# Pair 1's head parts are shared as pair 0's: queries by VectorE, keys by GpSimd and ScalarE

## The chip, the cores and the metric

The kernel runs on the 8 cores of one Trainium2 chip. Each core takes 8 of the 64 sequences, and no core waits for another. The metric is the device time of the slowest core in microseconds; less is better.

## What is computed

A tower of five layers over 64 sequences: a token layer (two dense layers with tanh, a square, two more, and a strided convolution over 375 inputs that leaves T = 188 tokens of D = 64 features), causal attention with 32 heads of 2, a mixture of 16 experts of which each token takes 2, attention with 8 heads of 8 in which each row keeps its 56 largest scores, and a feed-forward layer for the tokens that a router ranks first.

The change lies in the second attention (`_L1_attn_ref`), between the projection and the scores:

```python
q, k, v = (qkv[0], qkv[1], qkv[2])
q = _layernorm(q, q_gamma, q_beta)          # over the 8 features of a head
k = _layernorm(k, k_gamma, k_beta)
attn = jnp.einsum('bhnd,bhmd->bhnm', q, k) * scale
_, top_idx = jax.lax.top_k(attn, k_val)     # k_val = 56
...
attn = jax.nn.softmax(attn + mask, axis=-1)
```

## The kernel before

A core works on 4 pairs of sequences. The early layers run in 5 stages n: stages 0 and 1 are the two sequences of pair 0, one at a time, and stages 2, 3 and 4 are pairs 1, 2 and 3, both sequences together. All tiles of this part lie tokens on partitions: 94 partitions, 2 halves of a sequence.

Scores are made by bf16 matmuls to the accuracy of f32. So each normalised query and key is cut into three bf16 parts: cast it, subtract what was cast, cast the rest, subtract, cast again. The parts lie in `z1` (side 0 queries, side 1 keys) and are copied into up to three of 6 slots, which is what the widths 3, 2 and 1 times the data of the three casts are. TensorE then transposes `z1`, ScalarE copies the result to `qT1` and `kT1`, and TensorE makes the scores of 8 chunks.

For pair 0 (stages 0 and 1) the work is shared: `first_queries1` on VectorE does gain, shift, casts and subtractions of the queries (7 instructions), `first_gains1` and `first_rests1` on GpSimd do gain, shift and subtractions of the keys, and `first_keys1` on ScalarE casts the keys. For pairs 1 to 3, `gains1(i)` on GpSimd applies gain and shift to both sides in one instruction each (94x512), `parts1(i, r)` on ScalarE casts both sides in each of three rounds, and `rests1(i, r)` on GpSimd subtracts both sides after the first two rounds. `heads_T(i)` on TensorE waits for the last cast key (`k1_3`) and transposes.

Ahead of this, VectorE's `norm_heads(n)` normalises queries and keys; its last instruction writes the tile `c1` (which the profile calls hrg) or, for pair 0, `c1_first` (e_s). Behind it come the scores, VectorE's first maximum of each chunk (`max`), ScalarE's exponentials (`exps`), and VectorE's picks: 7 rounds that each find the 8 largest of a row and replace them. These are 39 instructions a chunk, 312 a pair, 1248 in all.

The order of each engine's queue is written out by hand (`PE_ORDER`, `ACT_ORDER`, `POOL_ORDER`, `DVE_ORDER`); an engine takes its queue strictly in order, and a wait at its head holds all that is behind it. In these lists `parts1:1.0` to `parts1:1.2` are ScalarE's casts for pair 1, `gains:1` and `rests:1` GpSimd's part, `heads:1` TensorE's transposes, `nh:2` the normalisation of stage 2, `yn:3` the attention output of stage 3, `h1:4` the added projection of stage 4, `a:2` the first attention of pair 2, `val:0` pair 0's weighted values, `un:0` and `kept:0` the exponentials and the difference that leave only kept weights. Picks have no place of their own: `fill()` puts as many of them as the next number of the list `FILLS` says ahead of most steps of VectorE's order and between the instructions of a step. By that list all 312 picks of pair 0 are issued before the last instruction of `nh:2`.

Of the kernel before, what the change touches and what calls it, by code (L numbers as in the profile page):

```python
# [16 lines left out]
ALU = mybir.AluOpType  # L17
# [8 lines left out]
T_IN, D = 375, 64  # L26
# [3 lines left out]
TP = T // 2  # L30
# [5 lines left out]
H1, HD1 = 8, 8  # L36
# [104 lines left out]
def ln_steps(x):  # L141
# [37 lines left out]
ACT_PARTS1 = ["q1_1", "k1_1", "q1_2", "k1_2", "q1_3", "k1_3"]  # L179
# [5 lines left out]
POOL_REST = ["g_gam", "g_bet", "rq1_1", "rk1_1", "rq1_2", "rk1_2"]  # L185
# [71 lines left out]
gexp:2 gT:2 x:2.0 x:2.1 tok:3.0 x:2.2 x:2.3 un:0.3 tok:3.1 x:2.4 x:2.5 tok:3.2 x:2.6 x:2.7 tok:3.3 x:2.8 x:2.9  # L257
un:0.4 tok:3.4 x:2.10 x:2.11 tok:3.5 x:2.12 ra:3 x:2.13 x:2.14 un:0.5 x:2.15 tok:3.12 a:2.0 tok:3.13 a:2.1 rb:3
moec:2 v1:0 a:2.2 a:2.3 val:0.2 parts:3.0 a:2.4 rd:2 val:0.3 a:2.5 a:2.6 val:0.4 un:0.6 rf:2 val:0.5 a:2.7 a:2.8
hn2T:2 val:0.6 a:2.9 hs:2 val:0.7 rg:2 a:2.10 a:2.11 val:0.8 un:0.7 a:2.12 val:0.9 parts1:1.0 a:2.13 val:0.10 a:2.14  # L260
parts1:1.1 val:0.11 a:2.15 parts1:1.2 val:0.12 y0T:3 heads:1 val:0.13 parts:3.1 yn0T:3 score:1.0 score:1.1 val:0.14
exps:1.0 rc:3 score:1.2 parts:3.2 score:1.3 exps:1.1 score:1.4 score:1.5 exps:1.2 exps:1.3 exps:1.4 score:1.6
exps:1.5 exps:1.6 score:1.7 val:0.15 rows:3.0 un:1.0 y1T:0 exps:1.7 rows:3.1 hn1T:3 rows:3.2 yn1T:0 rows:3.3 gexp:3
rows:3.4 rows:3.5 gT:3 rr:0 rows:3.6 v1:1 un:1.1 x:3.0 x:3.1 rows:3.7 x:3.2 h3T:0 v0:3 route:0 gelu0:0 x:3.3 x:3.4
# [18 lines left out]
x:0.11 x:0.12 x:0.13 x:0.14 x:0.15 h1b:1 x:1.0 x:1.1 x:1.2 x:1.3 x:1.4 x:1.5 x:1.6 x:1.7 x:1.8 x:1.9 x:1.10 x:1.11  # L283
fgains:0 x:1.12 x:1.13 sq:2 x:1.14 x:1.15 frests:0.0 frests:0.1 keep:0 fgains:1 frests:1.0 frests:1.1 kept:0.0 f1:2
f2:2 kept:0.1 h1b:2 kept:0.2 x:2.0 x:2.1 x:2.2 x:2.3 kept:0.3 x:2.4 x:2.5 x:2.6 x:2.7 x:2.8 x:2.9 kept:0.4 x:2.10
x:2.11 x:2.12 x:2.13 x:2.14 kept:0.5 x:2.15 sq:3 kept:0.6 gains:1 kept:0.7 rests:1.0 rests:1.1 f1:3 f2:3 h1b:3
kept:1.0 residual:0 keep:1 kept:1.1 x:3.0 x:3.1 order:0 x:3.2 x:3.3 x:3.4 x:3.5 kept:1.2 x:3.6 x:3.7 x:3.8 x:3.9 x:3.10 x:3.11
kept:1.3 x:3.12 x:3.13 x:3.14 x:3.15 kept:1.4 kept:1.5 gains:2 rests:2.0 kept:1.6 rests:2.1 h1b:4 kept:1.7 kept:2.0
x:4.0 x:4.1 x:4.2 x:4.3 x:4.4 x:4.5 x:4.6 x:4.7 kept:2.1 x:4.8 x:4.9 residual:1 keep:2 x:4.10 x:4.11 x:4.12 x:4.13 x:4.14
# [4 lines left out]
DVE_ORDER = """  # L294
nt:0 sc:0 lc:0.0 fk:0 lc:0.1 lc:0.2 frow:0.1 frow:0.3 frow:0.5 frow:0.7 nt:1 yn:0 sc:1 h1:0 lg:0 G:0 yn:1 h1:1 nt:2
lg:1 G:1 mx:0 nh:0 fq:0 sc:2 mx:1 max:0.0 max:0.1 nh:1 max:0.2 fq:1 max:0.3 max:0.4 max:0.5 max:0.6 max:0.7 yn:2
h1:2 lg:2 G:2 nt:3 sc:3 mx:2 nh:2 yn:3 max:1.0 h1:3 max:1.1 max:1.2 max:1.3 max:1.4 max:1.5 max:1.6 max:1.7 ba:0
lg:3 G:3 bn:0 mx:3 nh:3 yn:4 h1:4 max:2.0 max:2.1 max:2.2 max:2.3 lg:4 max:2.4 G:4 max:2.5 max:2.6 max:2.7 ba:1 bn:1
mx:4 nh:4 max:3.0 max:3.1 max:3.2 max:3.3 max:3.4 max:3.5 max:3.6 max:3.7 ba:2 bn:2 lk:0 ch:0.0 ch:0.1 ch:0.2 ch:0.3
ch:0.4 ch:0.5 ch:0.6 ch:0.7 ch:0.8 ch:0.9 ch:0.10 ch:0.11 ch:1.0 ch:1.1 ch:1.2 ch:1.3 ch:1.4 ch:1.5 ch:1.6 ch:1.7  # L300
# [19 lines left out]
]  # L320

CORE_SCALED = 4
# [7 lines left out]
def audio_tower(nc, dram, out):  # L330
    with ExitStack() as ctx:
        def sb(name, shape, dt=F32):
            return ctx.enter_context(nc.sbuf_tensor(name, shape, dt))
# [4 lines left out]
        def sem(name):  # L338
            return ctx.enter_context(nc.semaphore(name))
# [3 lines left out]
        for pack, (rows, members) in PACKS.items():  # L343
# [6 lines left out]
            for name, n in members:  # L350
# [32 lines left out]
        gam1 = sb("gam1", [TP, 2, P])  # L383
        bet1 = sb("bet1", [TP, 2, P])
# [9 lines left out]
        h1 = sb("h1", [TP, 4, D])  # L394
# [15 lines left out]
        hn2T = sb("hn2T", [P, T])  # L410
# [44 lines left out]
        c1_first, sq1_first = (e_s[0:TP, CHUNKS - 2 + n].rearrange("p t c -> p (t c)")[:, 0:512]  # L455
                               .rearrange("p (k n c) -> p k n c", k=2, n=4) for n in range(2))
# [34 lines left out]
        def bank(n):  # L491
            return ps_s[n // 2][:, n % 2, :]
# [19 lines left out]
        def rows_out(copy, i, f):  # L512
# [21 lines left out]
        act_p1, dve_p1, pool_p1 = (Steps(sem(e + "_first_parts1"), n) for e, n in  # L534
                                   (("act", ACT_PARTS1_FIRST), ("vector", DVE_PARTS1_FIRST), ("pool", POOL_PARTS1_FIRST)))
# [3 lines left out]
                      Steps(sem("pe_heads"), PE_HEADS, first=1), Steps(sem("pe_first_heads"), PE_HEADS_FIRST))  # L539
        act_f = Stages(Steps(sem("act_attend"), ACT_ATTEND), Steps(sem("act_middle"), ACT_MIDDLE),  # L540
                       Steps(sem("act_experts"), ACT_EXPERTS), Steps(sem("act_rest"), ACT_REST),
                       Steps(sem("act_parts1"), ACT_PARTS1, first=1),
                       Steps(sem("act_heads"), ACT_HEADS, first=1), Steps(sem("act_first_heads"), ACT_HEADS_FIRST))
        dve_f = Stages(Steps(sem("vector_middle"), DVE_MIDDLE), Steps(sem("vector_rest"), DVE_REST))
        pool_f = Stages(Steps(sem("pool_experts"), POOL_EXPERTS),
                        Steps(sem("pool_rest"), POOL_REST, first=1))
        pe_w, act_w = (Steps(sem(e + "_centred_weights"), ["turned", "centred"]) for e in ("pe", "act"))
        pe_s = Steps(sem("pe_scores"), PE_SCORE)
        act_s = Stages(Steps(sem("act_scores"), ACT_SCORE), Steps(sem("act_exps"), ACT_EXPS), Steps(sem("act_unkept"), ACT_UNKEPT))
# [29 lines left out]
        def centred1(n):  # L579

            return c1_first if n < 2 else c1

        def part_out1(copy, side, r, n):
            at = ((slice(0, 3), slice(3, 6, 2), slice(4, 5)), (slice(2, 5), slice(1, 6, 4), slice(0, 1)))[side][r]
            dst = z1[:, side, own(n)].rearrange("p n h s d -> p (n h) s d")[:, :, at, :]
            rows = len(places(n)) * H1
            src = centred1(n)[:, side, own(n)].rearrange("p n (h d) -> p (n h) d", d=HD1).unsqueeze(2).broadcast_to([TP, rows, 3 - r, HD1])
            return copy(dst, src)
# [28 lines left out]
        def _(pe):  # L617
# [354 lines left out]

            def heads_T(i):

                pe.wait_ge(*act_f.of("k1_3", i))
                for f in range(4):
                    side, u = f // 2, f % 2
                    for p in range(4):
                        for t in range(2):
                            c = T * p + TP * t  # L980
                            src = z1[:, side, 2 * t + u, 2 * p:2 * p + 2].rearrange("p h s d -> p (h s d)")
                            last = pe.transpose(bank(f)[:].bitcast(BF16)[:, c:c + TP], src, ident_b[0:TP, 0:TP])
                    last.then_inc(*pe_f.step(f"kqT{f}"))
# [547 lines left out]
        def _(pool):  # L1531
# [72 lines left out]
            def first_gains1(n):  # L1604

                pool.wait_ge(*dve_f.of("g_norm", n))
                x = c1_first[:, 1, own(n)]
                for what, w, op in (("g_gam", gam1, ALU.mult), ("g_bet", bet1, ALU.add)):
                    if what == "g_bet":
                        pool.wait_ge(*pool_p1.of("g_gam", n))  # L1610
                    pool.tensor_tensor(x, x, w[:, 1, 0:D].unsqueeze(1).broadcast_to([TP, 2, D]), op).then_inc(*pool_p1.step(what))

            def first_rests1(n, r):

                pool.wait_ge(*act_p1.of(f"k1_{r + 1}", n))
                x = c1_first[:, 1, own(n)].rearrange("p n (h d) -> p (n h) d", d=HD1)
                part1 = z1[:, 1, own(n)].rearrange("p n h s d -> p (n h) s d")[:, :, (2, 1)[r], :]
                pool.tensor_tensor(x, x, part1, ALU.subtract).then_inc(*pool_p1.step(f"rk1_{r + 1}"))

# [47 lines left out]
        def _(dve):  # L1667
# [19 lines left out]
            heads = lambda x: x.rearrange("p (h d) -> p h d", d=HD1)  # L1687
# [150 lines left out]
            def first_queries1(n):  # L1838

                dve.wait_ge(*dve_f.of("g_norm", n))  # L1840
                x = c1_first[:, 0, own(n)]
                dve.tensor_tensor(x, x, gam1[:, 0, 0:D].unsqueeze(1).broadcast_to([TP, 2, D]), ALU.mult).then_inc(*dve_p1.step("g_gam"))
                fill()
                dve.wait_ge(*dve_p1.of("g_gam", n))
                dve.tensor_tensor(x, x, bet1[:, 0, 0:D].unsqueeze(1).broadcast_to([TP, 2, D]), ALU.add).then_inc(*dve_p1.step("g_bet"))
                x = x.rearrange("p n (h d) -> p (n h) d", d=HD1)
                for r in range(3):
                    fill()
                    dve.wait_ge(*dve_p1.of(("g_bet", "rq1_1", "rq1_2")[r], n))
                    part_out1(dve.tensor_copy, 0, r, n).then_inc(*dve_p1.step(f"q1_{r + 1}"))  # L1850
                    if r < 2:
                        fill()
                        dve.wait_ge(*dve_p1.of(f"q1_{r + 1}", n))
                        part1 = z1[:, 0, own(n)].rearrange("p n h s d -> p (n h) s d")[:, :, (0, 3)[r], :]
                        dve.tensor_tensor(x, x, part1, ALU.subtract).then_inc(*dve_p1.step(f"rq1_{r + 1}"))
# [337 lines left out]
```

## Time and profile before

| what | before |
|---|---|
| median of 3 runs | 667.25 us (666.22 to 668.02) |
| the profiled execution | 668.37 us |
| its span, on the slowest core | 666.8 us (the cores: 661.4 to 666.8) |
| VectorE busy | 517.5 us, 78% |
| TensorE busy | 463.1 us, 69% |
| ScalarE busy | 435.6 us, 65% |
| GpSimd busy | 162.1 us, 24% |

Busy shares are means over the whole span. In the profile PE is TensorE, DVE VectorE, ACT ScalarE and POOL GpSimd; L2020 is line 2020 of the kernel; the lines 2015 and 2020 are the picks, 2003 the first maximum. An idle time in square brackets stands before an instruction with the engine that ended it. Times in an order of time are counted from the first instruction.

### The profile page before, as it was taken

The numbers are of one execution on the slowest core, as the hardware profiler recorded it, in microseconds if no ns is written. First come the engines' busy times: TensorE is split into PE (matmuls) and PEld (weight loads), VectorE is DVE, ScalarE is ACT, GpSimd is POOL, SyncE is SP. The second block draws the span as 40 slices with busy tenths as digits, with TensorE's granted clock in tenths as the row PEclk, the third lists the DMA queues.
The fourth block names the chain that finished last, engine by engine and source line by source line (L and its number), as shares of the span: only waits on it lengthen the run. The fifth ranks groups of instructions, "written<-read, shape, count | busy, mean of one in ns | idle before, by whom it ended". The sixth has DMA issues, their size and how long they took to land.

```text
span 666.8 us, 14721 instructions; the slowest of 8 cores (661.4 to 666.8 us)
## 1 busy us (share of the span) xinstructions
PE 463.1 (69%) x3709; PEld 273.3 (41%) x3709; DVE 517.5 (78%) x2505; ACT 435.6 (65%) x1196; POOL 162.1 (24%) x196
## 2 busy tenths in 40 slices
PE   4569977998945889883698997497676475533235
PEld 2335544654524435561453555243244243322122
DVE  5361223355999998818999999999999989999972
ACT  2356968789895688899779787976646833321221
POOL 7000005340122461150046314046113001110000
PEclk9999969699555798995569997688755555555555
DMA  6000000000000000000000000000000000000000
GB/s 196 32 2 1 2 1 1 2 2 2 2 0 2 2 1 2 3 1 2 0 2 0 3 3 1 2 1 1 0 2 0 2 0 1 0 0 1 1 18 6
DMA packets 1758, 5.11 MB, mean 8 GB/s; under 512 B 162, under 2 KB 1038, under 8 KB 1548
## 3 DMA queue, kind: packets, MB, share of 16 engines
q1 hardware_dynamic: 1676, 4.18, 2.0%
q8 instruction: 31, 0.51, 0.3%
q14 instruction: 51, 0.42, 0.2%
HBM read 3.80 MB, written 0.39 MB: 6 GB/s over the span
## 4 chain that ended last, share of the span: by engine, by line
PE 27%; DVE 23%; issue 22%; ACT 21%; POOL 3%; DMA 2%; ACTq 1%; DVEq 1%; SPq 0%; POOLq 0%
DVE w_s L2020 9%; DVE m L2015 7%; ACT e_s L1415 3%; PE ps_s L757 2%; PE ps_vx L1071 2%; PE ps_s L874 2%; ACT w_s L1405 2%; DMA pack_attn<-in_attn 2%; PE ps_y L785 2%; ACT squared L1495 2%; PE ps_s L766 1%; ACT w_s L1427 1%; ACT pt L1435 1%; ACT w_s L1402 1%; PE ps_y L891 1%
## 5 line engine op out<-in xcount | busy, mean ns | idle before, releaser
L2020 DVE MATCH_REPLACE8 w_s<-m,w_s 128x188 f32<-128x188 f32 x672 | 220.6, 337 | 0.0
L2015 DVE MAX8 m<-w_s 128x8 f32<-128x188 f32 x576 | 169.0, 341 | 0.3 <-DVE hn L2048 0.3
L1602 POOL TENSOR_TENSOR e_s<-e_s,w_s 128x564 f32<-128x564 f32 x31 | 42.8, 1380 | 209.0 <-ACT w_s L1427 209.0
L1597 POOL TENSOR_TENSOR hp<-hrg 128x376 f32<-128x376 f32 (+1 forms) x80 | 64.7, 825 | 55.4 <-ACT hrg L1337 45.8
L874 PE MATMUL ps_s<-hn1T,pack_up 128*128 128x376 f32 (+1 forms) x160 | 64.6, 495 | 8.6 <-ACT hrg L1337 7.2
L1299 ACT ACTIVATE e<-ps_s 128x752 f32<-128x752 f32 x64 | 51.4, 803 | 11.8 <-PE ps_y L789 7.9
L1435 ACT COPY pt<-ps_u 128x380 f32<-128x380 f32 x64 | 30.1, 471 | 41.5 <-PE ps_u L1059 41.1
L1057 PE MATMUL ps_u<-pack_tok,e_s 128*128 128x128 f32 x64 | 24.0, 375 | 47.7 <-POOL e_s L1602 29.3
L2020 DVE MATCH_VALUE_LOAD w_s<-m,w_s 128x8 f32 x672 | 52.6, 78 | 3.2 <-ACT e_s L1415 3.0
L1071 PE MATMUL ps_vx<-pt,vp 128*32 128x188 f32 (+2 forms) x384 | 38.7, 357 | 22.6 <-ACT pt L1435 22.6
L1335 ACT ACTIVATE hrg<-ps_s,pack_down 128x376 f32<-128x376 f32 (+1 forms) x80 | 41.8, 522 | 19.2 <-PE ps_s L875 18.6
L1427 ACT ACTIVATE w_s<-w_s,nmax 128x188 f32<-128x188 f32 x93 | 35.2, 446 | 17.9 <-DVE w_s L2020 17.8
L757 PE MATMUL ps_s<-hidden_keys,ident_b 128*128 128x496 bf16 x128 | 41.8, 411 | 7.2 <-ACT e L1300 5.9
L1071 PEld LDWEIGHTS ps_vx<-pt,vp 128*32 128x32 f32 x384 | 31.1, 142 | 33.5 <-issue 31.1
L1415 ACT ACTIVATE e_s<-w_s,nmax 128x188 f32<-128x188 f32 x96 | 36.3, 441 | 7.7 <-PE ps_u L1059 3.7
L874 PEld LDWEIGHTS ps_s<-hn1T,pack_up 128*128 128x128 f32 x160 | 28.8, 216 | 26.0 <-issue 24.7
L891 PE MATMUL ps_y<-hp,pack_down 128*64 128x376 f32 (+1 forms) x160 | 30.7, 461 | 9.5 <-POOL hp L1597 9.2
L1057 PEld LDWEIGHTS ps_u<-pack_tok,e_s 128*128 128x128 f32 x64 | 9.0, 141 | 60.8 <-issue 58.9
L2003 DVE MAX8 m<-w_s 128x8 f32<-128x188 f32 x96 | 27.4, 341 | 7.0 <-ACT w_s L1405 6.8
L1337 ACT COPY hrg<-ps_s 128x376 f32<-128x376 f32 (+1 forms) x80 | 32.7, 409 | 0.0
L785 PE MATMUL ps_y<-e,vp 128*32 128x188 f32 x448 | 31.6, 357 | 0.4 <-ACT e L1300 0.4
L766 PEld LDWEIGHTS ps_s<-qT,kT 15*128 15x128 bf16 x512 | 19.1, 97 | 30.4 <-issue 30.3
(375 smaller groups left out, 1002.8 us busy)
## 6 DMA issues: line engine op xcount, KB each, us to landing
pack_up<-in_up SPq DMA_DIRECT2D x1, 1160.5 KB, 12.9
x_in<-in_x SPq DMA_DIRECT2D x4, 187.5 KB
pack_attn<-in_attn SPq DMA_DIRECT2D x1, 602.5 KB, 10.3
pack_down<-in_down SPq DMA_DIRECT2D x1, 585.5 KB, 14.1
out<-x_in SPq DMA_DIRECT2D x4, 94.0 KB
pack_tok<-in_tok SPq DMA_DIRECT2D x1, 322.0 KB, 4.1
pack_taps<-in_taps SPq DMA_DIRECT2D x1, 275.4 KB
hsum<-in_rows SPq DMA_DIRECT2D x1, 2.5 KB
```

What stands on the lines that cost most here:

```text
L757: pe.matmul(ps_s[n % 2][:, b, 0:2 * UNIT], ident_b[:], hidden_keys[:].unsqueeze(1).broadcast_to([P, 2, UNIT]), start=True, stop=False, ski ...
L785: pe.matmul(o[32 * c:32 * c + 32, T * u:T * u + T], vp0[0][:, u, w], e0[:, n % 2, c, 0:T], start=(m == 0), stop=False, skip_group_check=True)
L874: pe.matmul(bank(e % 2)[:, c], w1e[:, e, :], hn1T_room[:, c], start=True, stop=True)
L1071: last = pe.matmul(ps_v[32 * g:32 * g + 32, T * u + n0:T * u + n1], vp1[m][:, u, 32 * h:32 * h + 32], pt[m][:, at:at + n1 - n0], start=(j ...
L1299: act.activation(dst[:, :, :, 0:T], src[:, :, :, 0:T], ACT.Exp)
L1335: act.activation(hr[:, e % RING, c], bank(e % 2)[:, c], ACT.Relu, bias=b1e[:, e:e + 1])\
L1415: last = act.activation(e_s[:, k, t, :], w_s[:, k, t, :], ACT.Exp, bias=nmax[:, k, t:t + 1])
L1427: last = act.activation(w_s[:, k, t, :], w_s[:, k, t, :], ACT.Exp, bias=nmax[:, k, t:t + 1])
L1597: pool.tensor_tensor(hp[:, e % RING, c], hr[:, e % RING, c], hg[:, e % RING, c], ALU.mult).then_inc(*pool_f.step(f"hp{e}"))
L1602: pool.tensor_tensor(e_s[:, k], e_s[:, k], w_s[:, k], ALU.subtract).then_inc(*pool_t.step(f"kept{k}"))
L2015: dve.max(m8[:, k, t, :], w_s[:, k, t, :]).then_inc(*dve_t.step(f"k{k}r{r}m{t}"))
L2020: dve.match_replace(w_s[:, k, t, :], m8[:, k, t, :], w_s[:, k, t, :], NEG)\
```

## The change

Pair 1 takes pair 0's way. In `ACT_ORDER` the three `parts1:1` become `keys1:2`, in `POOL_ORDER` `gains:1` and the two `rests:1` become `fgains:2` and `frests:2`, all in the same places, and in `DVE_ORDER` `fq:2` is put right behind `nh:2`. The functions of pair 0 now take the tile of their stage and its full width, and the counters of the old steps start with pair 2. `heads_T(1)` waits for VectorE's last query part and ScalarE's last key part. `FILLS` gets 7 zeros for the new places of `fq:2`, and ten of its later numbers change: one pick more ahead of `yn:4` and of `h1:4` (21 and 9 instead of 20 and 8), two fewer (12 for 14) after `h1:4`'s centring, and shifts of one or two picks from `max:3.1` to the end. The sum of the list stays 1248.

```diff
-hn2T:2 val:0.6 a:2.9 hs:2 val:0.7 rg:2 a:2.10 a:2.11 val:0.8 un:0.7 a:2.12 val:0.9 parts1:1.0 a:2.13 val:0.10 a:2.14
-parts1:1.1 val:0.11 a:2.15 parts1:1.2 val:0.12 y0T:3 heads:1 val:0.13 parts:3.1 yn0T:3 score:1.0 score:1.1 val:0.14
+hn2T:2 val:0.6 a:2.9 hs:2 val:0.7 rg:2 a:2.10 a:2.11 val:0.8 un:0.7 a:2.12 val:0.9 keys1:2.0 a:2.13 val:0.10 a:2.14
+keys1:2.1 val:0.11 a:2.15 keys1:2.2 val:0.12 y0T:3 heads:1 val:0.13 parts:3.1 yn0T:3 score:1.0 score:1.1 val:0.14
...
-x:2.11 x:2.12 x:2.13 x:2.14 kept:0.5 x:2.15 sq:3 kept:0.6 gains:1 kept:0.7 rests:1.0 rests:1.1 f1:3 f2:3 h1b:3
+x:2.11 x:2.12 x:2.13 x:2.14 kept:0.5 x:2.15 sq:3 kept:0.6 fgains:2 kept:0.7 frests:2.0 frests:2.1 f1:3 f2:3 h1b:3
...
-h1:2 lg:2 G:2 nt:3 sc:3 mx:2 nh:2 yn:3 max:1.0 h1:3 max:1.1 max:1.2 max:1.3 max:1.4 max:1.5 max:1.6 max:1.7 ba:0
+h1:2 lg:2 G:2 nt:3 sc:3 mx:2 nh:2 fq:2 yn:3 max:1.0 h1:3 max:1.1 max:1.2 max:1.3 max:1.4 max:1.5 max:1.6 max:1.7 ba:0
...
             def heads_T(i):
 
-                pe.wait_ge(*act_f.of("k1_3", i))
+                if i == 1:
+                    pe.wait_ge(*dve_p1.of("q1_3", i + 1))
+                    pe.wait_ge(*act_p1.of("k1_3", i + 1))
+                else:
+                    pe.wait_ge(*act_f.of("k1_3", i))
...
             def first_gains1(n):
 
                 pool.wait_ge(*dve_f.of("g_norm", n))
-                x = c1_first[:, 1, own(n)]
+                x = centred1(n)[:, 1, own(n)]
...
             def first_queries1(n):
 
                 dve.wait_ge(*dve_f.of("g_norm", n))
-                x = c1_first[:, 0, own(n)]
+                x = centred1(n)[:, 0, own(n)]
...
```

## Rows read from the trace of the kernel before

**Rows 1.** The page: span, VectorE's slices, and the costliest group (busy, mean ns).

```profile
span 666.8 us, 14721 instructions; the slowest of 8 cores (661.4 to 666.8 us)
...
DVE  5361223355999998818999999999999989999972
...
L2020 DVE MATCH_REPLACE8 w_s<-m,w_s 128x188 f32<-128x188 f32 x672 | 220.6, 337 | 0.0
```

**Rows 2.** Busy time by stretch: stretch, length, PE, PEld, DVE, ACT, POOL, PE clock, DMA.

```profile
283.00:300.00 17.00, 14.81 (x234) 10.50 (x226) 1.93 (x5) 16.64 (x37) 9.16 (x13) 1.00 0.01 2
...
312.00:400.00 88.00, 71.92 (x646) 40.64 (x648) 85.61 (x448) 70.60 (x186) 26.09 (x28) 0.82 0.01 2
```

**Rows 3.** VectorE in order of time, 250 to 308 us: start, us, engine, line.

```profile
268.31 0.42 DVE L1972 TENSOR_TENSOR h<-yn,h 94x256 f32<-94x256 f32 x1
...
281.37 0.69 DVE L1997 TENSOR_TENSOR hrg<-ps_vx,n 94x512 f32<-94x512 f32 x1
294.84 0.95 DVE L1862 RECIPROCAL rec<-ps_vx 94x128 f32<-94x128 f32 x1 [12.78 <-PE ps_vx L1009]
...
299.45 0.87 DVE L2003 MAX8 m<-w_s 128x8 f32<-128x188 f32 x3 [3.13 <-ACT w_s L1405]
```

**Rows 4.** GpSimd in order of time, 262 to 310 us.

```profile
282.20 1.28 POOL L1624 TENSOR_TENSOR hrg<-hrg,gam 94x512 f32<-94x512 f32 x1 [10.29 <-DVE hrg L1997]
...
284.86 1.38 POOL L1602 TENSOR_TENSOR e_s<-e_s,w_s 128x564 f32<-128x564 f32 x1
287.06 1.29 POOL L1634 TENSOR_TENSOR hrg<-hrg,z 94x256 f32<-94x256 f32 x2 [0.82 <-ACT z L588]
...
293.05 0.73 POOL L1573 TENSOR_TENSOR e<-qk,zq 94x256 f32<-94x256 f32 x1 [1.20 <-PE ps_y L789]
```

**Rows 5.** ScalarE in order of time, 268 to 312 us.

```profile
285.33 1.58 ACT L588 CAST z<-hrg 94x768 bf16<-94x768 f32 x2
286.80 0.81 ACT L1299 ACTIVATE e<-ps_s 128x752 f32<-128x752 f32 x1
...
288.34 0.80 ACT L1299 ACTIVATE e<-ps_s 128x752 f32<-128x752 f32 x1
...
289.28 1.13 ACT L588 CAST z<-hrg 94x512 bf16<-94x512 f32 x2
290.31 0.47 ACT L1435 COPY pt<-ps_u 60x380 f32<-60x380 f32 x1
...
291.94 0.71 ACT L588 CAST z<-hrg 94x256 bf16<-94x256 f32 x2 [0.21 <-POOL hrg L1634]
```

**Rows 6.** Busy time by stretch, as in rows 2, before and after the heads.

```profile
285.60:292.80 7.20, 6.90 (x118) 4.79 (x119) 0.00 (x0) 6.87 (x15) 3.23 (x5) 1.00 0.01 2
...
292.80:302.40 9.60, 6.63 (x81) 4.75 (x79) 3.44 (x9) 9.38 (x24) 4.39 (x7) 1.00 0.00 0
```

**Rows 7.** TensorE in order of time, 268 to 312 us.

```profile
287.92 0.29 PE L789 MATMUL ps_y<-e,vp 128*32 128x60 f32 x8
...
289.79 0.27 PE L1059 MATMUL ps_u<-pack_tok,e_s 128*60 128x128 f32 x1
...
290.93 0.84 PE L1071 MATMUL ps_vx<-pt,vp 128*32 128x188 f32 x12 [0.30 <-ACT pt L1435]
...
292.80 1.50 PE L982 MATMUL ps_s<-ident_b,z 94*128 94x94 bf16 x32
```

**Rows 8.** VectorE in order of time, pair 0's queries, both halves.

```profile
142.12 1.64 DVE L588 CAST z<-e_s 94x384 bf16<-94x384 f32 x1
143.86 1.59 DVE L1855 TENSOR_TENSOR e_s<-e_s,z 94x128 f32<-94x128 f32 x1
...
175.37 0.34 DVE L588 CAST z<-e_s 94x384 bf16<-94x384 f32 x1
```

**Rows 9.** GpSimd in order of time, 139 to 149.5 us.

```profile
142.42 1.12 POOL L1597 TENSOR_TENSOR hp<-hrg 128x188 f32<-128x188 f32 x2
```

**Rows 10.** VectorE in order of time, 396 to 425 us: stage 4's added projection.

```profile
409.92 0.42 DVE L1880 TENSOR_TENSOR h<-ps_vx,h 94x256 f32<-94x256 f32 x1 [0.77 <-PE ps_vx L829]
```

More of the change, by code:

```diff
@@ L541, in audio_tower @@
                        Steps(sem("act_experts"), ACT_EXPERTS), Steps(sem("act_rest"), ACT_REST),
-                       Steps(sem("act_parts1"), ACT_PARTS1, first=1),
+                       Steps(sem("act_parts1"), ACT_PARTS1, first=2),
                        Steps(sem("act_heads"), ACT_HEADS, first=1), Steps(sem("act_first_heads"), ACT_HEADS_FIRST))
@@ L545, in audio_tower @@
         pool_f = Stages(Steps(sem("pool_experts"), POOL_EXPERTS),
-                        Steps(sem("pool_rest"), POOL_REST, first=1))
+                        Steps(sem("pool_rest"), POOL_REST, first=2))
         pe_w, act_w = (Steps(sem(e + "_centred_weights"), ["turned", "centred"]) for e in ("pe", "act"))
@@ L1610, in first_gains1 @@
                         pool.wait_ge(*pool_p1.of("g_gam", n))
-                    pool.tensor_tensor(x, x, w[:, 1, 0:D].unsqueeze(1).broadcast_to([TP, 2, D]), op).then_inc(*pool_p1.step(what))
+                    pool.tensor_tensor(x, x, w[:, 1, 0:D].unsqueeze(1).broadcast_to([TP, len(places(n)), D]), op).then_inc(*pool_p1.step(what))
             def first_rests1(n, r):
                 pool.wait_ge(*act_p1.of(f"k1_{r + 1}", n))
-                x = c1_first[:, 1, own(n)].rearrange("p n (h d) -> p (n h) d", d=HD1)
+                x = centred1(n)[:, 1, own(n)].rearrange("p n (h d) -> p (n h) d", d=HD1)
                 part1 = z1[:, 1, own(n)].rearrange("p n h s d -> p (n h) s d")[:, :, (2, 1)[r], :]
@@ L1840, in first_queries1 @@
                 dve.wait_ge(*dve_f.of("g_norm", n))
-                x = c1_first[:, 0, own(n)]
-                dve.tensor_tensor(x, x, gam1[:, 0, 0:D].unsqueeze(1).broadcast_to([TP, 2, D]), ALU.mult).then_inc(*dve_p1.step("g_gam"))
+                x = centred1(n)[:, 0, own(n)]
+                dve.tensor_tensor(x, x, gam1[:, 0, 0:D].unsqueeze(1).broadcast_to([TP, len(places(n)), D]), ALU.mult).then_inc(*dve_p1.step("g_gam"))
                 fill()
                 dve.wait_ge(*dve_p1.of("g_gam", n))
-                dve.tensor_tensor(x, x, bet1[:, 0, 0:D].unsqueeze(1).broadcast_to([TP, 2, D]), ALU.add).then_inc(*dve_p1.step("g_bet"))
+                dve.tensor_tensor(x, x, bet1[:, 0, 0:D].unsqueeze(1).broadcast_to([TP, len(places(n)), D]), ALU.add).then_inc(*dve_p1.step("g_bet"))
                 x = x.rearrange("p n (h d) -> p (n h) d", d=HD1)
```

8 rows, old and new, of the table FILLS are left out of this document.

## The prediction

> **What bounds the kernel now.** I read the slices of the page first, then the busy time by stretch, then the order of time on each engine around the one stretch that the change edits. The slices [rows 1] show VectorE at nine tenths from about 170 us nearly to the end, with one hole: the slice from 283 to 300 us stands at 1. The stretches [rows 2] say the same in numbers: 85.61 us busy of 88 between 312 and 400 us, 1.93 of 17 between 283 and 300. VectorE's top-k picks are the bound, pair after pair, and the hole is the passage from pair 0's last pick to pair 1's first. Whatever shortens the hole shortens the whole run; whatever doesn't is hidden or paid beside it.
>
> The hole in order of time [rows 3]: VectorE normalises pair 1's heads at 281.37 (0.69 us, so to 282.06), then sits idle 12.78 us for the transposed attention output of the next stage (pair 2), and 3.13 us more for pair 1's first scores at 299.45. It has nothing else to do, since the fill list has all 312 picks of pair 0 issued before that normalisation (I counted the list along the order, before and after: 312 both times).
>
> What lies between on the other engines: GpSimd applies gain and shift to queries and keys together (1.28 us each) and later subtracts the rounded parts, two by two, 1.29 us a pair [rows 4]; ScalarE casts queries and keys in three rounds of two, 1.58, 1.13 and 0.71 us, scattered among the exponentials of pair 2's attention and the copies of pair 0's turned weights [rows 5]; then TensorE transposes the heads at 292.80 [rows 7].
>
> **Which of these ends last before the transposes?** ScalarE looks like the bound: 16.64 us busy of 17 [rows 2]. But TensorE's queue is fixed, the heads stand behind pair 2's last attention step, and from 285.60 to 292.80 TensorE is busy 6.90 of 7.20 us [rows 6], at a granted clock of 1.00, the 2.4 GHz level, so no faster one is left to gain there. Two engines are full at once and feed each other; the change relieves one of them. That is what my forecast rests on. After the heads, from 292.80 to 302.40, ScalarE is busy 9.38 of 9.60 us and TensorE 6.63 [rows 6]; there ScalarE alone is the bound, and the change takes nothing out of that stretch.
>
> **The change, part by part.**
>
> *Queries to VectorE.* Seven instructions, on 94x256 elements and less. Four are tensor operations with two inputs: 0.42 us each, as an add of that size takes [rows 3], together 1.68. Three are casts; pair 0's first cast of half the size took 0.34 us undisturbed [rows 8], so at most 0.68 each, together 2.04. With 0.10 us between dependent instructions (the gap between the two slow ones in [rows 8]) six times, 4.3 us: from 282.1 the last query part is there at about 286.5. The idle time of 12.78 us covers it [rows 3], so I cost it at nothing on VectorE. Without that cover it would be 4.3 us straight onto the bound, and what is queued behind it on VectorE (the attention output of the next stage, then the first maximum) would be late by as much; that begins only if the seven ended after 294.84.
>
> *Keys on GpSimd.* Four instructions stay but at half the size. An operation of 94x256 takes 0.73 us there [rows 4], so gain and shift are over at about 283.8 instead of 284.9. ScalarE's first cast was not waiting for them: it began at 285.33, behind its own queue [rows 5]. The kept-weights step behind them moves forward by the same 1.1 us, and its reader comes after 296 us. Cost nothing, gain nothing.
>
> *Casts off ScalarE.* Three of six go: half of 1.58, 1.13 and 0.71 us [rows 5], 1.71 us of busy time. What becomes of it, step by step. The first round ends 0.74 us sooner (half of the 1.47 us from 285.33 to the next start at 286.80). Two steps later ScalarE's exponential at 288.34 follows TensorE's weighted sum, whose last matmul ends at 287.92 + 0.29 = 288.21 [rows 7]: 0.13 us is the handover, so this start doesn't move, and the 0.74 us turn into idle time. The second round at 289.28 ends 0.5 us sooner, but the copy behind it needs TensorE's transpose, which ends at 289.79 + 0.27 = 290.06 [rows 7] and isn't sooner, as TensorE had no gap up to there; with the same handover the copy begins at 290.19 instead of 290.31 [rows 5]. That is 0.12 us. TensorE's next sum, which had waited 0.30 us for that copy [rows 7], begins 0.12 us sooner, and so do the rest of its queue and the heads: 292.68 instead of 292.80. The third round (with its 0.21 us of waiting for GpSimd [rows 5], which goes too) lies beside that work and no longer ends last: one cast from 291.5, over before 292.
>
> *Bounds.* The stretch can't give more than TensorE's idle time in it, 0.30 us [rows 6], as long as TensorE's queue and durations stay. At the other end is nothing. I take 0.12, the value that comes from following the handovers.
>
> *The new wait.* TensorE now waits ahead of pair 1's transposes for VectorE's last query part (286.5) and ScalarE's last key part (about 292.0), both before it gets there at 292.68. Behind that wait are the transposes, the attention output of the next stage and all scores of pair 1, and VectorE waits for these.
>
> *Fill list.* A handful of entries move by one or two picks, around the attention output of stage 4 and around pair 3's first maxima; the total stays 1248. VectorE idled 0.77 us before it added that stage's projection [rows 10]; one more pick ahead of it falls into this gap, and two fewer come afterwards. A pick costs about 0.34 us [rows 1]. Bounds: 0.77 us gained if the gap was the only thing that counted, 0.34 lost if one pick is put in front of something that waits. The entry to pair 2 looks set by ScalarE and TensorE rather than by VectorE, so I take zero.
>
> *Sum.* The profiled execution took 668.37 us, 1.57 more than its span of 666.8 [rows 1]. Less 0.12 it is 668.25. Taken off the median, 667.25 becomes 667.1. A measurement of this kernel tells about 0.3% from no change, 2.0 us: this forecast is no change.
>
> **Where a rule and the rows are weighed.** Pair 0's same split shows what two engines on one tile can do: the cast on VectorE took 1.64 us and the subtraction behind it 1.59, while GpSimd had work beside them, from 142.42 on for the first [rows 8, 9]; undisturbed, the cast of the same size took 0.34 in the second half [rows 8]. So the split can stall VectorE by about 1.3 us an instruction. The Trainium skill, "SBUF — State Buffer", section "Who interferes with whom", says that a VectorE instruction with two SBUF inputs contends with a GpSimd instruction that reads SBUF and that the loser blocks for the whole instruction; by that rule nearly all of the new VectorE work is serialised with GpSimd's key work, against this change, and the rows just named agree for the cast and the subtraction.
>
> Here GpSimd's work before 292 us would be two gains, the kept step and two subtractions, 4 x 0.73 + 1.38 = 4.3 us [rows 4]. If all of it stalled VectorE, the queries were ready at 290.8, still ahead of 292.68. By the sum nothing changes; the opposite order is a rival.
>
> **Rivals.**
>
> 1. *ScalarE's relief passes on whole* (chance 0.09). If ScalarE, not TensorE, paces the stretch, all of the 1.71 us comes off: 665.5. For it: 16.64 of 17 us busy, and the chain through casts and GpSimd ends 0.15 us before the heads (291.94 + 0.71 = 292.65) [rows 2, 5]. Against: TensorE's 6.90 of 7.20 [rows 6]. With the fill list's 0.77 as well it would be 664.8, and only with both does it pass 0.3%.
>
> 2. *GpSimd loses the port* (chance 0.06), slower. VectorE's instructions go first and hold up GpSimd's gain and shift for as long as VectorE has work of its own, at most the 4.3 us above. ScalarE casts in order; its first key cast at 285.33 would then stand in front of pair 2's exponentials. The decision point: shift later than 285.33, i.e. more than 1.5 us after the 283.8 reckoned. If the keys' two operations wait for three of VectorE's (0.42 + 0.42 + 0.68) that is just reached, nothing lost; if all 4.3 us go in ahead of the shift, it ends at 288.1 and 2.8 us are lost, 670.0. The middle, 1.4 us, gives 668.5. Against it: in pair 0 it was VectorE that was stalled, and GpSimd's two operations beside it went through in 1.12 us [rows 8, 9].
>
> 3. *The fill list decides* (chance 0.05): one pick in front of a waiting step, 0.34 us, 667.5; within no change.
>
> **How the numbers follow.** The forecast, 667.1 with 666.2 to 668.1 of its own (the spread of the runs before, 666.22 to 668.02), has 0.80. The range reaches from just under rival 1's 665.5 to just over the middle of rival 2, 665.2 to 668.8. Faster by over 0.3% (below 665.25) takes the half of rival 1 that comes with the fill list's gap, and 0.01 of the forecast's scatter: 0.06. Slower (above 669.25) takes the bad half of rival 2, and as much scatter: 0.04. Within: 0.90.
>
> **What would show it.** In the changed profile: seven VectorE instructions between 282 and 287 us and an idle time before the next reciprocal of about 8 us rather than 12.78; GpSimd's gains at 0.73 us; ScalarE idle in places between 285 and 292, up to 1.7 us; and the time from the heads' normalisation to pair 1's first maximum, 299.45 - 281.37 = 18.1 us [rows 3], almost unchanged. If that distance shrinks by more than 0.5 us, TensorE was not the pace and I am wrong; if it grows, GpSimd's shift or the last query part came late. A changed time with that distance unchanged would point to the fill list.

## The result and the profile after

The changed kernel takes 671.11 us (median of 6 runs, 670.16 to 672.31), the kernel before on the same chip 667.63 us (6 runs, 665.27 to 669.3). The ratio is 1.0053 with an interval of 1.0035 to 1.0071: slower by half a per cent, where no change was forecast. The profiled execution took 670.3 us, 1.8 more than its span of 668.5.

The page of the changed kernel (here core 7 is the slowest; before it was core 5), beside [rows 1]:

```profile
span 668.5 us, 14731 instructions; the slowest of 8 cores (660.8 to 668.5 us)
...
PE 465.4 (70%) x3709; PEld 270.9 (41%) x3709; DVE 521.9 (78%) x2512; ACT 434.1 (65%) x1193; POOL 160.0 (24%) x194
...
DVE  5361222366999999849999978899999989999972
...
PEclk9999968999555999995599957679855555555555
```

In slice 18 (284 to 301 us) VectorE stands at 4 instead of 1. That isn't its new work, which is over at 283.06 us; on this core everything lies 4.7 us earlier, and the first maximum at 294.60 already falls into the slice. In slices 24 to 26 (384 to 435 us) it stands at 7, 8 and 8 where it had nines, and the granted clock of slice 24 is 5 where it was 9. These are two different places. First the hole, in order of time on VectorE (idle time in square brackets), beside [rows 3]:

```profile
276.71 0.69 DVE L2001 TENSOR_TENSOR hrg<-ps_vx,n 94x512 f32<-94x512 f32 x1
277.50 0.42 DVE L1846 TENSOR_TENSOR hrg<-hrg,gam 94x256 f32<-94x256 f32 x1
278.03 0.77 DVE L1849 TENSOR_TENSOR hrg<-hrg,bet 94x256 f32<-94x256 f32 x1
278.90 0.90 DVE L588 CAST z<-hrg 94x768 bf16<-94x768 f32 x1
279.91 1.42 DVE L1859 TENSOR_TENSOR hrg<-hrg,z 94x256 f32<-94x256 f32 x1
281.43 0.42 DVE L588 CAST z<-hrg 94x512 bf16<-94x512 f32 x1
281.96 0.71 DVE L1859 TENSOR_TENSOR hrg<-hrg,z 94x256 f32<-94x256 f32 x1
282.77 0.29 DVE L588 CAST z<-hrg 94x256 bf16<-94x256 f32 x1
289.98 0.95 DVE L1866 RECIPROCAL rec<-ps_vx 94x128 f32<-94x128 f32 x1 [6.92 <-PE ps_vx L1013]
...
294.60 0.87 DVE L2007 MAX8 m<-w_s 128x8 f32<-128x188 f32 x3 [3.13 <-ACT w_s L1409]
```

The seven query instructions stand where they were forecast and end 6.35 us after the normalisation's start (283.06 - 276.71). The idle time falls from 12.78 to 6.92 us, and from the normalisation to pair 1's first maximum it is 294.60 - 276.71 = 17.89 us instead of 18.08 [rows 3]. On all eight cores this distance is 17.85 to 17.89 us, and was 18.05 to 18.09. So the edited stretch gained 0.2 us, and the loss lies elsewhere.

It lies about 105 us further on, inside pair 3's first attention. TensorE's order of time there, before (core 5) and after (core 7):

```profile
387.39 0.58 PE L757 MATMUL ps_s<-hidden_keys,ident_b 128*128 128x496 bf16 x2 [1.08 <-ACT e L1300]
...
391.81 0.67 PE L937 MATMUL ps_vx<-hsum,ones 1*94 1x256 f32 x2
392.41 0.67 PE L938 MATMUL ps_vx<-pack_attn,hn2T 128*94 128x256 f32 x2
```

```profile
382.17 0.58 PE L757 MATMUL ps_s<-hidden_keys,ident_b 128*128 128x496 bf16 x2 [1.70 <-ACT e L1304]
...
388.87 1.16 PE L937 MATMUL ps_vx<-hsum,ones 1*94 1x256 f32 x2
389.95 1.17 PE L938 MATMUL ps_vx<-pack_attn,hn2T 128*94 128x256 f32 x2
```

A wait for ScalarE's exponentials was 1.08 us and is 1.70; a few steps behind it the same matmuls take 1.16 us instead of 0.67. The granted clock over stretches of 3, 4 and 5 us says why; they begin at the end of that wait before, and 0.5 us behind it after (columns: stretch, its length, busy time of PE, PEld, DVE, ACT and POOL, then PEclk, DMA share, GB/s; before first, then after):

```profile
core 5: us, PE busy (x) PEld busy (x) DVE busy (x) ACT busy (x) POOL busy (x), PEclk, DMA share, GB/s
387.37:390.37 3.00, 2.98 (x54) 1.80 (x55) 3.00 (x18) 2.57 (x7) 0.00 (x0) 1.00 0.00 0
390.37:394.37 4.00, 4.00 (x38) 1.99 (x37) 4.00 (x23) 2.76 (x7) 1.39 (x1) 1.00 0.02 4
394.37:399.37 5.00, 5.00 (x94) 3.34 (x93) 5.00 (x23) 4.08 (x10) 0.00 (x0) 1.00 0.01 2
```

```profile
core 7: us, PE busy (x) PEld busy (x) DVE busy (x) ACT busy (x) POOL busy (x), PEclk, DMA share, GB/s
...
382.71:385.71 3.00, 3.00 (x47) 1.66 (x50) 3.00 (x17) 2.57 (x8) 0.00 (x0) 0.63 0.00 0
385.71:389.71 4.00, 4.00 (x42) 2.08 (x34) 4.00 (x22) 2.03 (x5) 1.38 (x1) 0.50 0.00 0
389.71:394.71 5.00, 5.00 (x21) 2.01 (x24) 0.94 (x4) 0.99 (x3) 0.00 (x0) 0.50 0.01 3
```

TensorE goes on at the 1.2 GHz level (0.50) where it had stayed at 2.4 GHz (1.00). In the last of these stretches VectorE is busy 0.94 of 5 us, because the picks that stand ahead of the next step in its order are done, and that step waits for pair 2's heads:

```profile
394.10 0.68 DVE L1996 TENSOR_REDUCE n<-hrg 94x64 f32<-94x512 f32 x1 [4.06 <-ACT hrg L1356]
397.85 0.22 DVE L1762 SCALAR_TENSOR_TENSOR n<-n 94x64 f32<-94x64 f32 x1 [0.76 <-ACT n L1492]
398.78 0.68 DVE L2001 TENSOR_TENSOR hrg<-ps_vx,n 94x512 f32<-94x512 f32 x1
```

Before, the reduction stood behind the picks without an idle time. Core by core, with all times counted from pair 1's normalisation: the end came after 385.2 to 385.5 us on all eight cores before. After, it comes after 385.2 to 385.6 us on cores 1, 3, 5 and 6, after 387.0 on cores 0 and 2, and after 391.8 and 391.9 on cores 7 and 4. The wait is longer on all eight (1.28 to 1.71 us against 1.08 to 1.11), but the four late ones are just those whose clock fell behind it: to a mean of 0.62 over 3 us and back at 1.00 a few us later on cores 0 and 2, to 0.50 for over 10 us on cores 4 and 7. The slowest core before was one that came late to the normalisation, 281.37 + 385.4 = 666.8 us. After, it is one that came there early and lost its clock: 276.71 + 391.8 = 668.5.

### The profile page after: what moved, and what is told of

It is laid out like the page before. It is cut to its first block, busy times and chain, and to the rows that moved or that the text cites. A ratio compares the mean times of both kernels' runs of the same rounds, so it can differ in the third digit from the quotient of the medians.

```text
span 668.5 us, 14731 instructions; the slowest of 8 cores (660.8 to 668.5 us)
## 1 busy us (share of the span) xinstructions
PE 465.4 (70%) x3709; PEld 270.9 (41%) x3709; DVE 521.9 (78%) x2512; ACT 434.1 (65%) x1193; POOL 160.0 (24%) x194
## 4 chain that ended last, share of the span: by engine, by line
PE 27%; DVE 24%; issue 23%; ACT 20%; POOL 2%; DMA 1%; ACTq 1%; DVEq 0%; SPq 0%; POOLq 0%
DVE w_s L2024 10%; DVE m L2019 7%; PE ps_s L757 3%; ACT e_s L1419 3%; PE ps_y L785 3%; PE ps_vx L1075 2%; PE ps_s L766 2%; ACT w_s L1409 2%; ACT squared L1499 2%; ACT pt L1439 1%; ACT w_s L1406 1%; ACT w_s L1431 1%; PE ps_s L986 1%; ACT e L1303 1%; PE ps_u L1061 1%
## 5 line engine op out<-in xcount | busy, mean ns | idle before, releaser
L874 PE MATMUL ps_s<-hn1T,pack_up 128*128 128x376 f32 (+1 forms) x160 | 62.4, 479 | 7.5 <-ACT hrg L1341 5.9
L785 PE MATMUL ps_y<-e,vp 128*32 128x188 f32 x448 | 33.3, 374 | 0.8 <-ACT e L1304 0.4
```

Source lines behind the costliest of these rows:

```text
L785: pe.matmul(o[32 * c:32 * c + 32, T * u:T * u + T], vp0[0][:, u, w], e0[:, n % 2, c, 0:T], start=(m == 0), stop=False, skip_group_check=True)
L874: pe.matmul(bank(e % 2)[:, c], w1e[:, e, :], hn1T_room[:, c], start=True, stop=True)
```

## The experiments

Theory A: the change lengthens TensorE's wait in pair 3's first attention, the clock falls behind it on some cores, and the slowest core is nearly always one of those. Rival B: the changed numbers of the fill list. Rival C: the edited stretch itself. A ratio is to the kernel before, run beside it, with its 95% interval in brackets. "Distance" below is from pair 1's heads' normalisation to pair 2's: 117.2 to 117.6 us before; in the changed kernel 117.0 to 117.6 where the clock stayed, 118.9 where the clock fell shortly, 122.0 where it fell for long.

**The fill list, both ways.** First the changed kernel with the numbers of before (eight of them differ, not ten):

```diff
-... 26, 8, 1, 1, 21, 1, 9, 1, 1, 12, 0, ... 60, 3, 10, 0, 1, 18, 1, 25, 25, 1, 10, 1, 8, 1, 1, 244
+... 26, 8, 1, 1, 20, 1, 8, 1, 1, 14, 0, ... 60, 2, 10, 1, 1, 17, 1, 25, 25, 1, 9, 1, 8, 1, 1, 246
```

> The change with the fill list of the kernel before (seven zeros put in for the new places of the queries, every other number as before). Theory A (TensorE's clock): the loss arises in pair 3's first attention, in front of the first stretch in which the fill numbers differ, so it stays: time about 671 us, 3 to 4 us over the kernel before, and on some cores TensorE's granted clock falls after the wait ahead of the ninth step of that attention. Rival B (the fill list): the loss goes, 667 to 668 us. Rival C (the shared part of the change, in the hole of pair 1): the loss stays too, but the distance from the heads' normalisation to pair 1's first maximum is what has grown; the changed kernel's trace has it at 17.9 instead of 18.1 us, which speaks against C.

Measured: 672.01 us, ratio 1.0089 (1.0075 to 1.0103). The wait is 1.28 to 1.71 us; the clock falls on cores 0, 2 and 6, at distances of 122.0, 118.8 and 122.0 us. Then the kernel before with the new numbers:

> The kernel before with the changed fill list (without the seven zeros). Theory A: no change beyond half a us, 667 to 668 us, no core with a lower clock in pair 3's first attention. Rival B: 670 to 672 us.

Measured: 666.53 us, ratio 0.9997 (0.9983 to 1.001), wait 1.08 to 1.11 us, no clock falls. The fill list costs nothing in the kernel before that could be measured, and with its old numbers the changed kernel is no faster. So rival B falls. Rival C falls too: in both slow kernels the edited stretch is 0.2 us shorter than before (17.85 to 17.89 us), not longer.

**The wait filled.** The changed kernel, with four matmuls that TensorE does instead of idling:

```diff
                     if n >= 2:
                         values(n - 2)
+                    if (i, n) == (3, 8):
+                        pe.wait_ge(*dve_f.of("ma", 3))
+                        for _ in range(4):
+                            pe.matmul(ps_x[:, 0:2 * UNIT], ident_b[:], hidden_keys[:].unsqueeze(1).broadcast_to([P, 2, UNIT]),
+                                      start=True, stop=True, skip_group_check=True)
```

> The changed kernel with four more matmuls of 496 columns on TensorE, into a free PSUM bank, in the wait ahead of the ninth step of pair 3's first attention (1.28 to 1.70 us in the changed kernel, 1.08 to 1.11 in the one before). Nothing reads what they write. Theory A: they lie inside the wait, TensorE's clock stays at its upper level on all cores there, the time from the heads' normalisation of pair 1 to that of pair 2 comes back to about 117.3 us on every core (it is 117.0 to 122.1), and the time to 667 to 668 us. Rivals B and C: the time stays at 670 to 672 us, or rises by the matmuls' own 0.8 us.

Measured: 667.6 us, ratio 1.0008 (0.9991 to 1.0025). TensorE's order of time and the clock on core 4, which had lost most:

```profile
380.11 1.01 PE L802 MATMUL ps_vx<-hidden_keys,ident_b 128*128 128x496 bf16 x4
381.88 0.58 PE L757 MATMUL ps_s<-hidden_keys,ident_b 128*128 128x496 bf16 x2 [0.76 <-ACT e L1309]
```

```profile
382.43:385.43 3.00, 3.00 (x57) 1.80 (x58) 3.00 (x18) 2.57 (x7) 0.00 (x0) 1.00 0.00 0
385.43:389.43 4.00, 4.00 (x43) 2.10 (x43) 4.00 (x23) 2.76 (x7) 1.39 (x1) 1.00 0.02 4
```

Nothing that the kernel needs came sooner here: the end of the wait lies 105.4 to 105.9 us behind the normalisation, as in the changed kernel. TensorE only had work in the wait, and in this execution the clock stays at 1.00 on all eight cores and the distance is 117.0 to 117.5 us on all of them.

**The wait lengthened in the kernel before.** Two ScalarE copies, whose results aren't used, in front of the exponentials that end the wait:

```diff
-                     "rf": lambda n: norm_root("f", n, dve_f, own(n)), "rg": heads_root,
+                     "rf": lambda n: (norm_root("f", n, dve_f, own(n)), lag(n)), "rg": heads_root,
+            def lag(n):
+                if n == 3:
+                    for m in range(2):
+                        act.copy(squared[:, 2 * m:2 * m + 2, :].rearrange("p n c -> p (n c)"), ident[0:TP, :])
```

> The kernel before, with two copies of 94x128 more on ScalarE behind the root ahead of that ninth step, about 0.5 us: the same wait of TensorE becomes about 1.6 us long, as it is on the two slowest cores of the changed kernel, and nothing else of the change is there. Nothing reads what they write. Theory A: TensorE's clock falls there on several cores, these lose 1.5 to 6.5 us by the normalisation of pair 2's heads, and the time is 670 to 674 us. Rivals B and C: VectorE has picks to do at that place, so 667.5 to 668.2 us.

Measured: 670.16 us, ratio 1.0058 (1.0035 to 1.0081), the same loss as by the change. The wait is 1.43 to 1.46 us on all cores (about 1.6 was expected), and the clock falls on two of them, 0 and 6, at distances of 122.6 and 122.8 us. Core 0:

```profile
382.63 0.58 PE L757 MATMUL ps_s<-hidden_keys,ident_b 128*128 128x496 bf16 x2 [1.46 <-ACT e L1300]
```

```profile
382.77:385.77 3.00, 3.00 (x40) 1.46 (x42) 3.00 (x18) 2.53 (x7) 0.00 (x0) 0.69 0.00 0
385.77:389.77 4.00, 4.00 (x45) 2.32 (x38) 4.00 (x22) 2.02 (x6) 1.38 (x1) 0.50 0.00 0
```

Theory A stands: the loss is taken from the changed kernel by filling this wait, and made in the kernel before by lengthening it.

**Why the wait grew.** The change touches nothing there. ScalarE's and VectorE's order of time ahead of the wait, before (core 5) and after (core 7):

```profile
384.23 0.25 ACT L1495 ACTIVATE squared<-cen 94x64 f32<-94x64 f32 x1
384.38 0.19 ACT L1495 ACTIVATION_READ_ACCUMULATOR squared<-cen 94x1 f32 x1
```

```profile
378.84 0.26 ACT L1499 ACTIVATE squared<-cen 94x64 f32<-94x64 f32 x1 [0.35 <-DVE cen L1774]
379.14 0.20 ACT L1499 ACTIVATION_READ_ACCUMULATOR squared<-cen 94x1 f32 x1
```

```profile
376.42 0.42 DVE L1970 SCALAR_TENSOR_TENSOR yn<-yn,lnt 94x256 f32<-94x256 f32 x1 [0.26 <-issue]
...
378.33 0.41 DVE L1774 SCALAR_TENSOR_TENSOR cen<-lnt,h 94x256 f32<-94x256 f32 x1
```

Two short stalls are new. From ScalarE's first square to the read of its sum it is 0.30 us instead of 0.15, on all cores. And VectorE stands still for 0.26 us ahead of a step of the chain that leads to `cen`, on all cores, waiting for nothing that the profile shows; on cores whose ScalarE runs ahead the square then waits for `cen`, 0.35 us here. Ahead of this place the edit takes three instructions off ScalarE and puts seven on VectorE, and nothing else is different on these engines. So the next two runs put the number of instructions back on one engine at a time:

```diff
                 part_out1(act.copy, 1, r, n).then_inc(*act_p1.step(f"k1_{r + 1}"))
+                if n == 2:
+                    act.copy(squared[:, r, 0:1], ident[0:TP, 0:1])
```

> The changed kernel with three one-element ScalarE copies, one behind each of pair 1's key casts, so that ScalarE again issues as many instructions up to pair 3's first attention as in the kernel before; nothing else is changed, and the copies' results aren't used. Theory A1 (the wait of TensorE in pair 3's first attention grew because a short stall of ScalarE that goes with an instruction's place in its program came to lie between the square and the read of its sum): the pitch from the square to the read goes back from 0.31 to about 0.15 us, the wait from 1.28 to 1.51 us back to 1.1 to 1.35, and the loss behind it on fewer cores; 667 to 669.5 us. Theory A2 (it grew for another reason, such as VectorE's seven instructions more): pitch and wait as in the changed kernel, 1.28 us and more, some cores losing 1.6 or about 5 us; 670.5 to 672.

Measured: 670.73 us, ratio 1.005 (1.0029 to 1.0072). Cores 0 and 1:

```profile
379.47 0.26 ACT L1501 ACTIVATE squared<-cen 94x64 f32<-94x64 f32 x1 [0.30 <-DVE cen L1776]
379.63 0.19 ACT L1501 ACTIVATION_READ_ACCUMULATOR squared<-cen 94x1 f32 x1
```

```profile
379.04 0.26 ACT L1501 ACTIVATE squared<-cen 94x64 f32<-94x64 f32 x1
379.20 0.18 ACT L1501 ACTIVATION_READ_ACCUMULATOR squared<-cen 94x1 f32 x1
```

The stall of ScalarE is gone on all cores (0.16 us), and the wait is back at 1.12 to 1.13 us on five of them, none of which loses its clock. But on cores 0, 2 and 4 the square waits 0.30 to 0.33 us for `cen`, TensorE 1.49 to 1.53 us, and all three lose it. A1 was right about its stall and wrong in taking it for the only one. The other side, the kernel before with seven small clears on VectorE:

```diff
                 dve.tensor_tensor(groups(c), src, wide8(3), ALU.mult).then_inc(*dve_f.step("g_norm"))
+                if n == 2:
+                    for m in range(7):
+                        dve.wait_ge(*dve_f.of("g_ssq", n))
+                        dve.memset(ahead[:, m // 4, m % 4:m % 4 + 1], 0.0)
```

> The kernel before with seven four-byte-wide clears on VectorE behind pair 1's normalisation of the heads (each some 0.06 to 0.1 us, inside the 12.78 us hole; the tile cleared is cleared anyway later). VectorE then has as many instructions ahead of pair 3's first attention as in the changed kernel, and ScalarE as many as before. Theory A1 (ScalarE's places lengthen the wait): TensorE's wait stays at 1.08 to 1.11 us on all cores, no core loses anything behind it, 666 to 668 us. Theory A2 (VectorE's places lengthen it): the wait is 1.25 to 1.7 us, cores with 1.6 or about 5 us lost, 669.5 to 672.

Measured: 666.65 us, ratio 1.001 (0.9993 to 1.0027). Core 0:

```profile
375.29 0.42 DVE L1966 SCALAR_TENSOR_TENSOR yn<-yn,lnt 94x256 f32<-94x256 f32 x1 [0.26 <-issue]
...
377.20 0.41 DVE L1770 SCALAR_TENSOR_TENSOR cen<-lnt,h 94x256 f32<-94x256 f32 x1
```

VectorE's stall of 0.26 us appears on every core of the kernel before, seven clears having been added 100 us earlier. On cores 0, 4 and 5 the square waits 0.21 to 0.23 us for `cen` and TensorE 1.40 to 1.43 us, as A2 has it; on four others the wait is 1.11 to 1.13, near what A1 has, and on core 3 it is 1.24. No clock fell in this execution, and the time is unchanged over the 12 runs: a longer wait on some cores is no loss by itself. Neither forecast holds whole: each engine's stall adds its part to the wait.

**Both stalls answered, no matmul added.** The changed kernel with the three copies, and with VectorE's centring two picks sooner:

```diff
-    1, 1, 1, 17, 1, 1, 1, 1, 1, 9, 1, 1, 26, ...
+    1, 1, 1, 17, 1, 1, 1, 0, 0, 11, 1, 1, 26, ...
```

> The changed kernel with the three one-element ScalarE copies behind pair 1's key casts (their results aren't used) and two picks moved in the fill list: in stage 3's mixture the one ahead of the last centring's sum and the one behind it go to the place behind the centring, so that VectorE's centred values are there some 0.5 to 0.6 us sooner. No matmul is added. Theory A (the time was lost by TensorE's longer wait, and that is longer by ScalarE's 0.15 us between square and read on all cores and by VectorE's late centring on some): no square waits for the centring, TensorE's wait is 1.1 to 1.15 us on all cores, no core loses 1.6 or 5 us in pair 3's first attention, 666 to 668 us. Rival (the change loses its time in some other way and the waits only go with it): 669.5 to 672.

Measured: 668.33 us, ratio 1.0003 (0.9986 to 1.0019). The wait is 1.08 to 1.09 us on five cores and 1.33 to 1.36 on three (1.1 to 1.15 was expected; on these three ScalarE still stands idle for 0.14 to 0.16 us until `cen` is there); no clock falls, and no core loses. With both stalls answered the loss is gone, so the rival falls. The copies alone had left it at 670.73 us; the two picks alone were not run. That none of the three cores with 1.33 us and more lost its clock isn't certain to repeat, as the table at the end shows; over the 12 runs the time lies between 665.35 and 669.56 us, no higher than the kernel before.

**Two waits filled.** The granted clock also falls early in both kernels, at 83 to 88 us, near a wait of TensorE that ends at 85 to 89 us and is 2.8 us long on most cores. The order of time does not show it to be the cause: on most cores the clock falls inside the wait, on one core of each kernel ahead of it, on one or two just behind it. Eight more matmuls there, beside the four above, in each kernel (`keep_busy` issues the matmul shown above as often as its second argument says):

```diff
+                if n == 0:
+                    pe.wait_ge(*dve_f.of("h1", 0))
+                    keep_busy(ps_u, 8)
                 pe.wait_ge(*dve_f.of("hn1", n))
```

> The kernel before with matmuls whose results aren't used in two waits of TensorE: four of 128x496 in the wait of pair 3's first attention, and eight in the wait of 2.78 us ahead of the first mixture's inputs at 84 us (they start when the added projection of stage 0 is there). In the profile before the granted clock stands at 0.50 from 87 to 92 us on all cores and at 0.5 to 0.65 up to 98. Theory A (an idle TensorE loses its clock, and what stands behind it is late): the clock at 87 to 98 us is nearer 1.0, the heads' normalisation of pair 1 comes 1 to 3 us sooner, 664.5 to 666.5 us. If the clock doesn't answer to the filled wait: 667, with 0.50 there as before.

> The changed kernel with the same two waits filled. Theory A: as the kernel before with both waits filled, 664.5 to 666.5 us, with no core losing anything in pair 3's first attention and the distance from the heads' normalisation to the first maximum at 17.9 us, 0.2 less than before. If the loss of the change doesn't hang on the clock: 1.0 to 1.006 times the kernel before, 668 to 671 us.

Measured: 665.58 us from the kernel before (ratio 0.9983, 0.9965 to 1.0001) and 665.63 us from the changed one (0.9987, 0.997 to 1.0004). In the profiled executions pair 1's normalisation comes 1.1 and 1.7 us sooner on the mean of the cores (1 to 3 were expected), and no clock falls in pair 3's first attention. From 87 to 92 us on core 0, the kernel before and the same with both waits filled:

```profile
87.00:92.00 5.00, 4.29 (x14) 2.70 (x14) 0.09 (x1) 3.62 (x9) 0.00 (x0) 0.50 0.00 0
```

```profile
87.00:92.00 5.00, 3.24 (x24) 1.88 (x24) 1.04 (x6) 4.95 (x10) 0.00 (x0) 1.00 0.00 0
```

The clock answers there too, but in part. Core 0 is one of the best: over these 5 us the clock is 0.50 to 0.57 in the two kernels as they were, and 0.59 to 1.00 with the matmuls, 1.00 on two cores of each kernel. Both intervals reach 1, so that this beats the kernel before isn't settled. With the waits filled the two kernels are alike, 665.6 us: the shared work of pair 1 by itself is worth nothing that could be measured.

## Why the prediction was wrong

**Right: the hole.** Seven instructions on VectorE were put at 4.3 us and took 283.06 - 277.40 = 5.66, hidden as argued; about 8 us of idle time were to be left, 6.92 were. The first subtraction took 1.42 us instead of 0.42, beside GpSimd's `kept` step, and GpSimd's first gain 0.97 instead of 0.73 [rows 4]:

```profile
277.54 0.97 POOL L1615 TENSOR_TENSOR hrg<-hrg,gam 94x256 f32<-94x256 f32 x1 [10.29 <-DVE hrg L2001]
278.66 0.73 POOL L1615 TENSOR_TENSOR hrg<-hrg,bet 94x256 f32<-94x256 f32 x1
279.64 1.40 POOL L1606 TENSOR_TENSOR e_s<-e_s,w_s 128x564 f32<-128x564 f32 x1 [0.26 <-ACT w_s L1431]
281.67 0.72 POOL L1622 TENSOR_TENSOR hrg<-hrg,z 94x256 f32<-94x256 f32 x1 [0.62 <-ACT z L588]
```

Four of the seven were stretched in this way. The shift, the first cast and both subtractions end 0.28 to 0.41 us behind the GpSimd instruction that was under way when they began (it ends at 278.51, 279.39, 281.04 and 282.39).

For the shift and the subtractions this is what the rule of the Trainium skill, "SBUF — State Buffer", section "Who interferes with whom", says of two SBUF inputs beside a GpSimd instruction that reads SBUF, and the trace agrees with it. It cost nothing here, as the idle time covered it.

**Right: TensorE paces.** ScalarE's key casts take 0.85, 0.61 and 0.40 us, 1.56 less than the 3.42 of both sides [rows 5] (1.71 was the estimate), and ScalarE waits for TensorE in return:

```profile
283.69 0.80 ACT L1303 ACTIVATE e<-ps_s 128x752 f32<-128x752 f32 x1 [0.85 <-PE ps_y L789]
...
287.93 1.51 PE L986 MATMUL ps_s<-ident_b,z 94*128 94x94 bf16 x32
```

Heads 0.12 us sooner were forecast; counted from the normalisation they came 0.21 sooner (287.93 - 276.71 = 11.22 us, before 292.80 - 281.37 = 11.43), and the first maximum 0.19. Rivals 1 and 2 did not happen.

**Not contradicted: the fill list at zero.** In the kernel before, the new numbers give a ratio of 0.9997, but its interval runs from 1.1 us gained to 0.7 lost and is wider than the bounds of -0.77 and +0.34 us. In the changed kernel the old numbers gave 1.0089 and the new ones 1.0053, in separate sets of runs; whether the new numbers help there was not measured side by side.

**Wrong: the sum ended at the first maximum.** It took 0.12 us off the profiled time and let everything behind keep its length. The condition "as long as TensorE's queue and durations stay" was put to the edited stretch, where it held, and to no other. That the granted clock moves behind that stretch stood in the prediction's own rows, 0.82 from 312 to 400 us beside the 1.00 of the hole [rows 2]. 105 us later the durations changed: 0.67 to 1.16 us for the same matmul. The term that was missing is +1.6 us or about +6.4 us on those cores whose clock falls, four of eight in the profiled execution, and the slowest core pays it. The chance for slower, 0.04, held no such case.

**Wrong: the last test.** "A changed time with that distance unchanged would point to the fill list" treated these two as the only places where the change could act. The time changed, the distance hardly did (0.19 us), and the fill list was not the cause. A third effect of any edit had been left out: it changes how many instructions each engine has issued, and with that where short stalls fall. A stall that looks the same, 0.28 us with nothing in the profile to wait for, stood on VectorE in the trace before, at another instruction:

```profile
337.78 0.16 DVE L1758 SCALAR_TENSOR_TENSOR lnt<-lnt 94x4 f32<-94x4 f32 x1 [0.28 <-issue]
```

## What to carry to other kernels

When an edit is costed at nothing because its stretch hides it, look along the rest of TensorE's path for waits of about a microsecond behind which the clock still stands at 1.00: a few tenths more there can cost several microseconds, on whichever cores it hits, and the slowest core is the metric. An edit that adds or removes instructions can supply those tenths far from where it was made. If the time changes and the edited stretch doesn't, lay all cores side by side from a common point, find the first place where they part, and fill or shorten the wait just ahead of it.

## What was not expected of the hardware

The clock behind waits of nearly the same length. In the eight unfilled kernels the wait in pair 3's first attention was read on all 64 cores:

| wait | cores | of these, clock fell behind it |
|---|---|---|
| 1.08 to 1.13 us | 30 | 0 |
| 1.24 to 1.36 us | 14 | 3 |
| 1.40 to 1.53 us | 16 | 5 |
| 1.70 to 1.71 us | 4 | 4 |

In the changed kernel cores 0 and 1 both waited 1.28 us, with the same order of work ahead of it; one lost its clock and the other didn't. What decides between such cores was not found. Where it fell, the distance was 118.3 to 118.9 us (4 cores) or 121.6 to 122.8 (8 cores); on the 52 other cores it is 116.1 to 117.9. On those eight the stretch from pair 2's heads to pair 3's was longer as well, 100.7 to 102.2 us where all other cores have 98.8 to 99.9. The table has one execution of each kernel, so the counts are small.

The short stalls. 0.15 us on ScalarE came and went with three one-element copies issued 100 us earlier, and 0.26 us on VectorE with seven instructions, each time on all eight cores of the execution and at the same instruction. That they go with the number of instructions issued ahead of them is shown by these runs; what in the chip makes them is not.
